# An image's spectral filter moved from one pass of the loop into the next, in front of its feed-forward

### Which function is being tuned?

```python
# layer 0: inverted bottleneck, depthwise 5x5 with kernels routed per image, squeeze and excite
x = L0_conv(x)
# layer 1: group norm, local window attention (top 8 of a 7x7 window), 1x1 feed-forward, residual
x = L1_conv(x)
# layer 2: spectral filter over the 784 tokens, then a feed-forward with an fp8 product
h = relu(bn1(layernorm(x) @ w1.T))
F = fft(h, over the tokens, ortho)           # here: cosine and sine products of folded halves
re = relu(F.re * r - F.im * i + rb);  im = relu(F.im * r + F.re * i + ib)
y = ifft(re + 1j * im).real @ w2.T           # here: w2 first, then the inverse products
x = x + bn2(y)
x = x + ffn0(layernorm(x))
# layer 3: linear attention, then a second such feed-forward
x = x + linear_attention(layernorm(x))
x = x + ffn1(layernorm(x))
```

### What does the change do?

The spectral filter leaves stage `b` and becomes the head of stage `c`, one pass later. Layer norm of its input (`fn`) stays in `b` and ends the chain of that stage; the normalised tokens `xl` and `xh` (the input plus the folded shift) are carried over the barrier. The filter then runs from the pass's first instruction to the second inverse transform, between the squeeze and excite, the projection and the first similarities of stage `b`. It uses PSUM tiles PD and PC in place of PC and PB, and stage `b` turns `v` in PB. Its buffers get other places in `big`: `spec` has four planes for six, `U` leaves the room of `sq`. Its output is added in place to `xh`, in four VectorE operations in place of one of ScalarE and four of VectorE. The order of all engines changes with it; the order of TensorE, before and after, with the waits that are named below:

On ScalarE, three table loads are written by hand (to the table of SiLU ahead of `rest(8)`, to that of Ln and Exp ahead of `rest(14)`, and back ahead of `rest(15)`), and the two activations `silu_conv((0, 1))` come ahead of `rest(14)`. The core of the diff, without the orders shown above:

```diff
-        spec = big[0:C, 0:6 * 2 * NF].rearrange("p (s c f) -> p s c f", s=6, c=2)
-        h_at = 6 * 2 * NF
-        hE = big[0:FT, h_at:h_at + NFT * FH].rearrange("p (j c) -> p j c", j=NFT)
-        hO = big[0:FT, h_at + NFT * FH:h_at + 2 * NFT * FH].rearrange("p (j c) -> p j c", j=NFT)
+        hE = big[0:FT, 0:NFT * FH].rearrange("p (j c) -> p j c", j=NFT)
+        hO = big[0:FT, NFT * FH:2 * NFT * FH].rearrange("p (j c) -> p j c", j=NFT)
+        u_at = NT * WIN + FT
+        U = big[0:FT, u_at:u_at + 2 * NFT * C].rearrange("p (k c) -> p k c", k=2 * NFT)
+        spec_at = 3 * NT * WIN - 4 * 2 * NF
+        spec = big[0:C, spec_at:spec_at + 4 * 2 * NF].rearrange("p (s c f) -> p s c f", s=4, c=2)
...
         ex = v[:]
-        odd = v[:, 0:NF]
-        fwd = ln_t[:, 0:NF]
-        bwd = ln_t[:, NF:T]
-        U = sq_room[0:FT, 0:2 * NFT * C].rearrange("p (k c) -> p k c", k=2 * NFT)
...
-            turns = [("C", 0), ("E", 4), ("E", 5), ("C", 1), ("E", 6), ("E", 7), ("E", 8)] + [("C", q) for q in range(2, 6)] \
-                + [("R", 0)] + [("C", q) for q in range(6, NQUAD)] + [("E", j) for j in range(EARLY)]
+            turns = [("C", 0)] + [("E", j) for j in range(EARLY, UNITS)] + [("C", q) for q in range(1, 5)] + [("R", 0)] \
+                + [("C", q) for q in range(5, 8)] + [("E", j) for j in range(EARLY)] + [("C", 8)]
...
                         sp.wait_ge(ready["kept"], emptied("E", min(2 * n + 3, UNITS - 1)))
-                        for s in range(0, RIN, 2 if n == 0 else 1):
+                        for s in range(RIN):
                             sp.dma_start(hR[s::RIN, 8 * n:min(8 * n + 16, 2 * PAIRS), 0:RUN], group_rows(n, s))\
...
                         move_rows(2)
+                        move_rows(4)
                         if b:
                             sp.wait_ge(ready["pw"], 2)
                         move_sums(0)
-                        move_rows(4)
-                        move_sums(1)
-                        move_sums(2)
                     if a and nxt:
                         sp.wait_ge(ready["expand"], UNITS - EARLY)
                         sp.wait_ge(ready["x_shifted"], 1)
                         sp.dma_start(xcur[:], io["x"][bass.ds(i + 1, 1)].rearrange("o c t -> (o c) t"))\
                           .then_inc(ready["x_loaded"], 16)
                     if a:
-                        for q in range(3, 7):
+                        for q in range(1, 7):
                             move_sums(q)
                     if nxt:
...
                     if a:
-                        for q in range(7, NQUAD):
-                            move_sums(q)
+                        move_sums(7)
                     if nxt:
                         move_rows(0)
+                    if a:
+                        move_sums(8)
+                    if nxt:
                         sp.wait_ge(ready["kerg"], 16 * RIN)
                         sp.wait_ge(ready["rows_moved0"], 16 * RIN)
                     if a:
...
+                            pe.wait_ge(ready["attn_out"], 1)
...
+                    def spectrum(half_c, part):
+                        if not c:
+                            return
+                        p = (PD, PC)[half_c]
+                        pe.wait_ge(ready["folded"], 2)
+                        for j in range(NFT):
+                            m = pe.matmul(p[0:C, part, 0:NF], (hE, hO)[part][:, j, half_c * C:(half_c + 1) * C],
+                                          cst["dft"][:, j, part * NF:(part + 1) * NF], start=(j == 0), stop=(j == NFT - 1))
+                        m.then_inc(ready["spectrum"], 1)
+                    def projected(part):
+                        if not c:
+                            return
+                        pe.wait_ge(ready["mixed"], 4)
+                        for k in range(NFT):
+                            fn = min(FT, NF - k * FT)
+                            for half_c in (0, 1):
+                                m = pe.matmul(PD[0:fn, part, k * C:(k + 1) * C],
+                                              spec[:, 2 * part, half_c, k * FT:k * FT + fn], cst["f_w2"][:, half_c, :],
+                                              start=(half_c == 0), stop=(half_c == 1))
+                        m.then_inc(ready["projected"], 1)
+                    def inverse(part):
+                        if not c:
+                            return
+                        pe.wait_ge(ready["U"], 4)
+                        for j in range(NFT):
+                            fn = min(FT, NF - j * FT)
+                            m = pe.matmul(PD[0:C, part, 0:NF], U[0:fn, part * NFT + j, :], cst["idft"][0:fn, part * NFT + j, :],
+                                          start=(j == 0), stop=(j == NFT - 1))
+                        m.then_inc(ready["inverse"], 1)
...
+                    def mix(half_c):
+                        if not c:
+                            return
+                        p = (PD, PC)[half_c]
+                        rd, im = (cst["f_mix"][:, half_c, k:k + 1] for k in (0, 1))
+                        imag = p[0:C, 1, 0:NF]
+                        P, Q, S, R = (spec[:, k, half_c, :] for k in range(4))
+                        dve.wait_ge(ready["spectrum"], 2 * half_c + 2)
+                        dve.wait_ge(ready["mix_r"], half_c + 1)
+                        dve.scalar_tensor_tensor(Q, imag, im, P, ALU.mult, ALU.add).then_inc(ready["sums"], 1)
+                        dve.wait_ge(ready["mix_i"], half_c + 1)
+                        dve.scalar_tensor_tensor(R, imag, rd, S, ALU.mult, ALU.add).then_inc(ready["sums"], 1)
+                        dve.scalar_tensor_tensor(P, imag, im, P, ALU.mult, ALU.subtract)
+                        dve.scalar_tensor_tensor(S, imag, rd, S, ALU.mult, ALU.subtract).then_inc(ready["differences"], 1)
+                    def mixed(half_c):
+                        if not c:
+                            return
+                        dve.wait_ge(ready["differences"], half_c + 1)
+                        for part in (0, 1):
+                            dve.wait_ge(ready["rectified"], 2 * half_c + part + 1)
+                            s = spec[:, 2 * part, half_c, :]
+                            dve.scalar_tensor_tensor(s, s, 0.0, spec[:, 1 + 2 * part, half_c, :], ALU.min,
+                                                     ALU.add if part else ALU.subtract).then_inc(ready["mixed"], 1)
+                    mirror = slice(T - 1, T // 2, -1)
+                    def odd_sides():
+                        if not c:
+                            return
+                        dve.wait_ge(ready["inverse"], 1)
+                        dve.scalar_tensor_tensor(xh[:, 0:NF], PD[0:C, 1, 0:NF], bnf[:, 0, 0:1], xh[:, 0:NF], ALU.mult, ALU.add)
+                        dve.scalar_tensor_tensor(xh[:, mirror], PD[0:C, 1, 1:NF - 1], bnf[:, 0, 0:1], xh[:, mirror],
+                                                 ALU.mult, ALU.subtract).then_inc(ready["sides"], 1)
+                    def even_sides():
+                        if not c:
+                            return
+                        dve.wait_ge(ready["inverse"], 2)
+                        dve.wait_ge(ready["sides"], 1)
+                        dve.scalar_tensor_tensor(xh[:, 0:NF], PD[0:C, 0, 0:NF], bnf[:, 0, 0:1], xh[:, 0:NF], ALU.mult, ALU.add)
+                        dve.scalar_tensor_tensor(xh[:, mirror], PD[0:C, 0, 1:NF - 1], bnf[:, 0, 0:1], xh[:, mirror],
+                                                 ALU.mult, ALU.subtract).then_inc(ready["attn_out"], 1)
+                    if c:
+                        dve.wait_ge(ready["hA"], 1)
+                        dve.wait_ge(ready["f_h"], 2)
+                        for folded, op in ((hE, ALU.add), (hO, ALU.subtract)):
+                            dve.scalar_tensor_tensor(folded.rearrange("p (b j) c -> p b (j c)", b=2), PC[0:FT, :, 0:2 * FH], 0.0,
+                                                     hA[:].rearrange("p (b j) c -> p b (j c)", b=2), ALU.max, op)\
+                               .then_inc(ready["folded"], 1)
                     excite()
                     scale_projections()
-                    if c:
-                        token_stats("ffn0", PD, st2, mv2)
+                    mix(0)
                     layer0_out(0)
+                    mixed(0)
                     layer0_out(1)
...
+                    odd_sides()
+                    def pooled():
+                        if not nxt:
+                            return
                         if a:
                             dve.wait_ge(ready["x_loaded"], 16)
                         dve.tensor_reduce(pool[:], xcur[:], AX.X, ALU.add).then_inc(ready["pooled"], 1)
-                    rest(2)
                     if b:
...
+                            if t == 1:
+                                even_sides()
+                            if t == 3:
+                                pooled()
...
```

(89 more changed lines are left out.)

293 lines of the change are left out of this document (118 added, 175 removed).

### Where does the old version spend its time?

How to read it: one execution, slowest core, us unless ns; L and a number is a source line. 1 busy time by engine, 2 the same in 40 slices (tenths; PEclk the granted TensorE clock), 3 DMA queues, 4 the chain that set the end, 5 groups by cost and what they waited for, 6 DMA issues and landing times. The chain is left out here.

```text
span 9008.5 us, 130877 instructions
## 1 busy us (share of the span) xinstructions
PE 7372.5 (82%) x47744; PEld 4711.0 (52%) x47744; DVE 4394.8 (49%) x13285; ACT 3721.7 (41%) x8843; POOL 2543.4 (28%) x2575
## 2 busy tenths in 40 slices
PE   5888888888888888888888888888888888888886
PEld 3555555555555555555555555555555555555554
DVE  2454454554544545545445445455454454454554
ACT  2334444444444444444434444444444444444443
POOL 3222232232232322322323223223223222232230
PEclk9888899999899989998989999899999889999997
DMA  4222223222222222232222222322222222223220
GB/s 83 50 43 56 43 47 57 44 48 54 39 55 44 49 54 45 47 57 38 53 43 50 56 43 47 57 44 49 54 40 54 46 47 56 43 48 56 44 47 6
DMA packets 766806, 437.03 MB, mean 49 GB/s; under 512 B 375793, under 2 KB 753923, under 8 KB 766556
## 3 DMA queue, kind: packets, MB, share of 16 engines
q1 hardware_dynamic: 697122, 380.77, 22.7%
q10 hardware_dynamic: 69632, 55.59, 3.2%
HBM read 25.01 MB, written 19.27 MB: 5 GB/s over the span
## 5 line engine op out<-in xcount | busy, mean ns | idle before, releaser
L1356 POOL TENSOR_TENSOR wmat<-c_diag,kerg 128x320 f32<-128x320 f32 x2304 | 2189.3, 976 | 4601.1 <-PE PA L449 3533.0
L449 PE MATMUL PA<-hR,wmat 128*64 128x196 f32 x23040 | 2462.2, 361 | 434.2 <-PEq L1384 343.4
L449 PEld LDWEIGHTS PA<-hR,wmat 128*64 128x64 f32 x23040 | 1681.9, 148 | 1170.9 <-issue 862.3
L804 ACT ACTIVATE accR<-PA 128x392 f32<-128x392 f32 x576 | 282.9, 491 | 1486.5 <-PE PA L449 1477.5
L645 PE MATMUL PC<-v 96*112 96x308 f32 (+2 forms) x896 | 397.0, 544 | 360.7 <-DVE big L1230 266.4
L823 ACT ACTIVATE accC<-accC,bn 128x784 f32<-128x784 f32 (+1 forms) x320 | 330.3, 1033 | 396.0 <-issue 203.2
L509 PE MATMUL PB<-accC,wps 128*96 128x448 f32 (+3 forms) x1280 | 465.8, 505 | 0.0
L864 ACT ACTIVATE room<-PD 128x784 f16<-128x784 f32 x384 | 312.2, 813 | 300.3 <-PE PD L422 296.8
L478 PE MATMUL PA<-xcur,c_exp_w 96*128 96x392 f32 x1024 | 412.3, 515 | 1.5 <-ACT h1p L810 1.3
L645 PEld LDWEIGHTS PC<-v 96*112 96x112 f32 x896 | 152.8, 213 | 496.1 <-DVE big L1230 300.1
L770 PE MATMUL PB<-c_idft,sq 99*96 99x393 f32 (+1 forms) x1024 | 403.4, 540 | 0.6 <-ACT sq L1022 0.6
(11 more groups left out here) (218 smaller groups left out, 11986.9 us busy)
## 6 DMA issues: line engine op xcount, KB each, us to landing
hR<-h1p SPq DMA_DIRECT2D x768, 212.0 KB, 5.4
accC<-accR SPq DMA_DIRECT2D x512, 196.0 KB, 3.6
hR<-h1p ACTq DMA_DIRECT2D x256, 212.0 KB, 5.7
hR<-h1x SPq DMA_DIRECT2D x512, 53.0 KB, 5.6
kerg<-kernp SPq DMA_DIRECT2D x512, 50.0 KB, 2.4
xcur<-in_x SPq DMA_DIRECT2D x64, 294.0 KB, 5.6
out_dram<-xw SPq DMA_DIRECT2D x64, 294.0 KB, 2.6
accC<-accR SPq DMA_DIRECT2D x128, 98.0 KB, 2.6
```

Source lines behind the costliest of these rows:

```text
L449: ins = pe.matmul(PA[64 * t:64 * t + 64, bank("C", q), p % 2 * CW:(p % 2 + 1) * CW], wmat[:, p % WSLOTS, t, dx].rearrange("p c r -> p (c r ...
L804: A(accR[:, n % ASLOTS, :], src, ACT.Identity).then_inc(ready["kept"], 1)
L1356: m = gp.tensor_tensor(wmat[:, p % WSLOTS, t], cst["diag"][:].unsqueeze(1).unsqueeze(3).to_broadcast([128, K5, GC, ROUT]), taps.unsqueeze( ...
```

### What were the times without the change?

| | |
|---|---|
| time, median of 3 runs | 8996.04 us (8948.47 to 9013.68) |
| profiled execution, own time | 9010.29 us |
| its span | 9008.5 us |
| TensorE busy | 7372.5 us (82%) |
| VectorE busy | 4394.8 us (49%) |
| ScalarE busy | 3721.7 us (41%) |
| GpSimd busy | 2543.4 us (28%) |
| DMA, mean | 49 GB/s |
| TensorE clock granted, mean | 0.896 of full speed |

### Did it help?

The kernel now needs 5.4% more time.

The changed kernel takes 9465.15 us (median of 4 runs, 9455.64 to 9470.65), the kernel before 8985.57 us beside it: a ratio of 1.0535, 95% interval 1.0494 to 1.0576. It is slower by 480 us; forecast were 8710 us.

A forecast was written before the change was run, and what follows sets the result against it. TensorE was taken to set the pace; 12 us a pass won less 8 lost gave 4 to 5 us, some 290 us over 64 passes, to 8710 us, 8 times in 10 between 8440 and 8980.

The forecast's parts named there:

- TensorE sets the pace, and a pass shortens only where it waits or runs slowly: Whole loop: TensorE is busy 82% of the span, in order; its work stays, so only waits won and lost count.
- The wait ahead of the third similarity, 4.2 us a pass, goes, and that for the local block's output shrinks: Pooled sum moved, load earlier, inverse transform in gap: about 7 us; convolution ahead of output: 5 us, slow stretches included.
- Slow stretches go with the waits and give 3 us and more: Behind the third similarity's wait TensorE takes 1.37 us for what later takes 0.77 us; some 3 us a pass won.
- The first feed-forward's statistics queue with the top-8 search: 3 us: First feed-forward: its statistics now queue with the top-8 search; a loss of 3 us a pass.
- The end of the pass loses 5 us: Last feed-forward's turn to turn back, 8.4 us, covered by about 1.5 us of convolution; 5 us lost, uncovered hidden products included.
- The missing cover that it named: Last feed-forward's chain: four convolution steps, about 1.5 us, where projections, an inverse transform and an expansion stood.
- The strongest way to the other side: Serial chain from filter to second feed-forward; ten hand-overs a microsecond late lose 16 us: 9250 us; slower by over 1%: 0.15.
- Twelve less eight: Waits won less waits lost: 4 to 5 us a pass, some 290 us over 64 passes, to 8710 us.

The follow-up runs named there:

- run 47: Not a follow-up run: the words are from "Both kernels run 47,744 matmul records", TensorE's count in the kernel before and the changed kernel.

### Why was the prediction wrong?

The main cause: the change put the four layer-norm round trips of a pass (tokens turned by TensorE, scaled by VectorE and ScalarE, turned back) where VectorE had other work queued ahead of their steps, or TensorE had too little else to issue, or both. TensorE's waits for the normalised tokens rose from 94 to 968 us over the run, against 750 us of other waits that the change won, and its idle time from 1636 to 2017 us. With three orders changed (the first norm's scaling ahead of most of the top-8 search, eight convolution steps moved ahead of its turn back, the two middle norms ahead of VectorE's mixing and routing) and the filter left in its new place, idle time was 1640 us and the time 9155 us. With six spare matmuls a pass in the two short gaps ahead of the first feed-forward, which kept TensorE's clock up, the time was 9001 us, a ratio of 1.002 (0.9997 to 1.0042) to the kernel before. So 310 us of the 480 us went with the orders and 154 us with the slow clock behind short gaps, and the filter did not have to move back for it.

That is a balance, and not a proof that the filter's new place is free: its projections wait 184 to 186 us in each of these kernels, where they waited 41 us, and 550 us of waits for norms are left in the kernel with the three orders. What the last norm of the pass would give, still with some 3 us of wait a pass, was not settled. Nor was the kernel before run with spare matmuls or with the new place of VectorE's mixing, which now stands behind the filter's norm and stood ahead of it; part of the 464 us might be had there as well.

Point by point:

- *TensorE sets the pace, and a pass shortens only where it waits or runs slowly.* Right. Both kernels run 47,744 matmul records, and 381 of the 445 us between the profiled executions are its idle time, 64 slower running.
- *The wait ahead of the third similarity, 4.2 us a pass, goes, and that for the local block's output shrinks.* Right: 266.4 us to none and 174.1 to 28.1 us. With smaller ones, 12 us of waits a pass were won, as many as the forecast had with the slow stretches included.
- *Slow stretches go with the waits and give 3 us and more.* Not kept. The wait ahead of the similarities is gone and their products run faster (605 to 450 ns each), but slow stretches stand behind new gaps, and TensorE's busy time rose by 1 us a pass. The forecast priced the clock on the winning side only.
- *The first feed-forward's statistics queue with the top-8 search: 3 us.* This term was sized at less than half. It is 5.7 us ahead of the turn back and 0.9 us ahead of the quantised tokens. The queue that the forecast named is 2.4 us of it, in which VectorE works off the replacements with the norm's input ready. The rest had no price: the convolution ahead of the turn back runs out 5.7 us before the tokens come. Scaling ahead of the search gave 100 us, eight convolution steps moved into the gap 76 us.
- *The norms in the middle of the pass* had no term at all, and this is the step that failed most. The filter's norm went from 80.2 to 272.7 us and the attention's from 4.5 to 121.1 us, 4.8 us a pass together, and the projections of the filter, also without a term, wait 184.2 us where they waited 40.9, 2.2 us a pass. Ahead of the local block's output VectorE now mixes the next projections, and ahead of the filter's norm it routes the next kernels. With these two moved behind the norms the kernel took 9161 us, 305 us less: the dearest of the three edits. Of it, 138 us are the wait for the filter's norm, 28 us that for the block's output, and 123 us faster running, of which 70 us lie far from the edit. The attention's wait did not move (121 to 122 us), and its cause was not tested.
- *The end of the pass loses 5 us.* Right in size: 3.2 us ahead of the last turn back, and 1.6 and three times 0.9 us for tokens and hidden products, 7.5 us, against about 2.4 before. The missing cover that it named is real as well: with the four early expansions (products of the next image's first layer) put back, two ahead of the last turn back and two behind it, the waits for the norms at the turn backs and for the tokens fell by 164 us. But more was lost elsewhere: that kernel took 9772 us, and one with the expansions spread as before the change and four of a pass's row moves issued by ScalarE 9759 us. In the first the row moves come late and the pass's end costs 152 us more, in the second they hold ScalarE for 3.9 us, and TensorE's busy time rose by 285 and 237 us.
- *The strongest way to the other side* had the sign and named the late hand-overs, 9250 us, for a serial chain of the long stage. The runs speak against the chain as what binds: eight convolution steps moved, with the chain's own steps the same, took 139 us of idle time away, and the filter's norm, which isn't in the chain, was the dearest to free.
- *The sums.* Twelve less eight is 4 us a pass, 256 us and 8740 us, where 290 us and 8710 us were put; and ten hand-overs of 1 us give 10 us, not the 16 us from which 9250 us came. Neither slip decides anything here.

The balance a pass: 4 us were to be won and 7 were lost. Of these 11 us, 4.8 are the middle norms, 2.2 the filter's projections, 3.6 the first feed-forward's norm, and 4 the clock (3 put as won, 1 lost); against them, about 2.7 us more of waits were won than the forecast had without its slow stretches, and small waits make up the rest.

TensorE's slow and fast rows differ by two (1.51 against 0.84 us for the same turn back), at granted clocks of 0.50 and 1.00. The Trainium skill (TensorE: Matmul & The Clock Gate, Part 1: The HAM clock gate) has the clock at half rate unless recent activity releases it, with half and full as its two states; the traces agree, since stretches read 0.50, 0.99 or 1.00, or a mixture where they hold a step. Of the 148 us by which the kernel with three orders stays above the one before, 144 us are busy time for the same records.

### What carries over to other kernels?

When work is moved between stages that share engines in a written order, list every round trip that leaves the pacing engine and comes back, and for each ask two things of the new order: what stands ahead of its steps in the other engines' queues, and how much independent work the pacing engine has left to issue there. Price both for the round trips that merely got new neighbours too: here the two norms in the middle added 309 us of waits and the filter's own projections 143 us. And read idle and busy time apart, since a filled wait can be given back as slow clock: here a gap cut into short ones with thin work between them gained nothing in time until it was filled.

### What did the runs show of the hardware?

- Half clock isn't bound to one long gap. Two gaps of 1.6 and 1.5 us, with small products between, were followed by some 14 us at granted clocks of 0.50 to 0.54, in a stretch whose last 6 us were 5.98 us busy. Six spare matmuls a pass cut this to about 3 us and gave 154 us.
- Slow stretches move with the timing. The filter's projections took 303 us in the changed kernel, 230 to 233 us in four kernels and 398 us in a fifth, though no edit touched them and their wait stayed at 184 to 186 us.
- Four DMA issues of 212 KB row moves hold ScalarE's queue for 3.86 us, nearly 1 us each, in which it starts no activation (4432.00 to 4435.86 us, in the kernel with the expansions put back and four row moves on ScalarE).
- A load of ScalarE's table takes 1.28 us, and in the changed kernel the next activation starts right behind it (load at 4435.19, activation at 4436.49 us). The Trainium skill (ScalarE: Activation LUTs, What ACT_TABLE_LOAD costs) has 1.283 us for the load, as here, and adds 1.38 us of drain for every switch, which this trace does not show.
